# A Fourier-mixer block with FFN: one batch loaded sooner, one W transform moved out of the prologue, and the later shuffles issued by GpSimd

## The edit

1. Batch 8's x load stands after WD 5 in the list, no longer after WD 7.
2. The w_in and w_out loads, and the magnitudes, are spread over more groups; the scales stay in group 5.
3. Batch 9's WD is no longer in the prologue, and its ST and NM stand behind batch 0's XT. The bank rotation starts at 0, not 2.
4. For the images after the first (groups 8 and up, Nyquist 1 and up) GpSimd issues the shuffles, on semaphores `l1_slot_in` and `nyq_l1_slot_in`, and the waits of ScalarE and TensorE go by these.
5. GpSimd's part of the layer-1 splits counts on a semaphore of its own; which engine does which split is still set in the prologue.

```diff
+        if n == PER_IMG - 3:
+            out += [(XL, PER_IMG, 0)]
         if n == PER_IMG - 1:
-            out += [(XL, PER_IMG, 0), (ST, PER_IMG, 0), (NM, PER_IMG, 0), (SS, 0, 0)]
+            out += [(ST, PER_IMG, 0), (NM, PER_IMG, 0), (SS, 0, 0)]
...
-    extra = {1: [(WL, i, 0) for i in range(PIECES)], 2: [(WOL, i, 0) for i in range(PIECES)]}
-    for i in range(4):
-        extra[3 + i // 2] = extra.get(3 + i // 2, []) + [(MG, 2 * i, 0), (MG, 2 * i + 1, 0)]
-    extra[5] = [(SC, 0, 0)]
+    extra = {1: [(WL, 0, 0), (WL, 1, 0)], 2: [(WL, 2, 0), (WL, 3, 0)], 3: [(WOL, 0, 0), (WOL, 1, 0)],
+             4: [(WOL, 2, 0), (WOL, 3, 0)], 5: []}
+    for i in range(8):
+        extra[3 + i // 3] += [(MG, i, 0)]
+    extra[5] += [(SC, 0, 0)]
...
-    out += [(XL, n, 0), (XL, n + 1, 0), (XL, n + 2, 0), (IW, 0, 0), (IW, 0, 1), (AG, 0, 0), (ST, n, 0), (NX, 0, 0)]
-    out += [(XH, 0, 0), (XT, 0, 0), (NM, n, 0), (WD, n, 0), (WD, n, 1)]
+    out += [(XL, n, 0), (XL, n + 1, 0), (XL, n + 2, 0), (IW, 0, 0), (IW, 0, 1), (AG, 0, 0), (NX, 0, 0)]
+    out += [(XH, 0, 0), (XT, 0, 0), (ST, n, 0), (NM, n, 0)]
...
-    pro, _ = give(prologue(), list(range(8)), 2)
+    pro, _ = give(prologue(), list(range(8)), 0)
...
# SyncE
-                if i.kind == SH:
+                if i.kind == SH and i.n < PER_IMG:
                     shuffle(i.n, i.part)
-                if i.kind == NSH:
+                if i.kind == NSH and i.n == 0:
                     nyq_shuffle(i.n)
...
# GpSimd
+            def shuffle(g, half):
+
+                pool.wait_ge(g_evac, g * CCH + 2 * half + 2)
+                if g >= 1:
+                    pool.wait_ge(l1_done, (g - 1) * CCH + 2 * half + 2)
+                for r in range(2):
+                    for j in range(2):
+                        blocks = slice(4 * half + j, 4 * half + j + 3, 2)
+                        pool.dma_start(l1in[r * BS:(r + 1) * BS, blocks],
+                                       gf[j * BS:(j + 1) * BS, 2 * half:2 * half + 2, r]).then_inc(l1_slot_in[half], DMA)
...
             def work(i):
+                if i.kind == SH and i.n >= PER_IMG:
+                    shuffle(i.n, i.part)
+                if i.kind == NSH and i.n >= 1:
+                    nyq_shuffle(i.n)
...
# TensorE, layer 1
-                pe.wait_ge(l1_in[q // 2], (g + 1) * 4 * DMA)
+                if g >= PER_IMG:
+                    pe.wait_ge(l1_slot_in[q // 2], (g + 1 - PER_IMG) * 4 * DMA)
+                else:
+                    pe.wait_ge(l1_in[q // 2], (g + 1) * 4 * DMA)
```

More of the change, by code:

```diff
@@ L304, in metaformer @@
     start = [i.kind for i in PRO].index(SC)
-    LO_ON_POOL = [at for at, i in enumerate(PRO) if i.kind == LO and not start < at <= start + 40 and i.n < PER_IMG - 1]
+    ON_POOL = [(i.n, i.part) for at, i in enumerate(PRO)
+               if i.kind == LO and not start < at <= start + 40 and i.n < PER_IMG - 1]
     def spectrum_rows(n):
@@ L431, in metaformer @@
             "quarters", "win_T", "win_hi_done", "win_lo_done", "wout_step"))
+        l1_slot_in, nyq_l1_slot_in = sems("l1_slot_in"), sem("nyq_l1_slot_in")
         x0_in, x1_early, x1_in = sems("x0_in", TPB), sems("x1_early", PBUF), sems("x1_in", XBUF)
@@ L439, in metaformer @@
         hdft_done, g_hi, g_evac = sem("hdft_done"), sem("g_hi"), sem("g_evac")
-        o1_hi, o1_lo, nyq_g_hi, nyq_o1_hi, nyq_o1_lo = (sem(n) for n in (
-            "o1_hi", "o1_lo", "nyq_g_hi", "nyq_o1_hi", "nyq_o1_lo"))
+        o1_hi, o1_hi_pool, o1_lo, nyq_g_hi, nyq_o1_hi, nyq_o1_lo = (sem(n) for n in (
+            "o1_hi", "o1_hi_pool", "o1_lo", "nyq_g_hi", "nyq_o1_hi", "nyq_o1_lo"))
         l1_done, l1_act, l2_done, relu_done, shrunk = (sem(n) for n in (
@@ L687, in o1_high @@
                 pool.tensor_tensor(l2in[0:PAIR, 0, 2 * q:2 * q + 2, :].rearrange("p n f -> p (n f)"), o1[0:PAIR, q % 2],
-                                   sinv[0:PAIR, 0:1].to_broadcast([PAIR, 2 * FQ]), ALU.mult).then_inc(o1_hi, 1)
+                                   sinv[0:PAIR, 0:1].to_broadcast([PAIR, 2 * FQ]), ALU.mult).then_inc(o1_hi_pool, 1)
             def wout_split(i):
@@ L702, in wout_split, with nyq_shuffle @@
                     pool.tensor_tensor(wout_lo[:, m], wout_raw[:, m], wout_hi[:, m], ALU.subtract).then_inc(wout_step, 1)
+            def shuffle(g, half):
[7 more added lines that the diff above has]
+                                       gf[j * BS:(j + 1) * BS, 2 * half:2 * half + 2, r]).then_inc(l1_slot_in[half], DMA)
+            def nyq_shuffle(i):
+                pool.wait_ge(nyq_g_evac, i + 1)
+                if i >= 1:
+                    pool.wait_ge(nyq_l1_done, i)
+                for r in range(2):
+                    for j in range(2):
+                        pool.dma_start(nyq_l1in[r * BS:(r + 1) * BS, j:j + 7:2],
+                                       nyq_g[j * BS:(j + 1) * BS, :, r]).then_inc(nyq_l1_slot_in, DMA)
             def work(i):
+                if i.kind == SH and i.n >= PER_IMG:
+                    shuffle(i.n, i.part)
+                if i.kind == NSH and i.n >= 1:
+                    nyq_shuffle(i.n)
                 if i.kind == ST:
@@ L716, in work @@
                     rsqrt3(i.n)
-            for at, i in enumerate(PRO):
+            for i in PRO:
                 work(i)
-                if i.kind == LO and at in LO_ON_POOL:
+                if i.kind == LO and (i.n, i.part) in ON_POOL:
                     o1_high(i.n, i.part)
@@ L834, in o1_low @@
             def o1_low(g, q):
-                dve.wait_ge(o1_hi, g * 4 + q + 1)
+                before = sum(at < (g, q) for at in ON_POOL)
+                if (g, q) in ON_POOL:
+                    dve.wait_ge(o1_hi_pool, before + 1)
+                else:
+                    dve.wait_ge(o1_hi, g * 4 + q + 1 - before)
                 hi, lo = (l2in[0:PAIR, i, 2 * q:2 * q + 2, :] for i in range(2))
@@ L1000, in hdft_out @@
             def hdft_out(g, q, bk):
-                if g >= 1:
+                if g > PER_IMG:
+                    act.wait_ge(l1_slot_in[q // 2], (g - PER_IMG) * 4 * DMA)
+                elif g >= 1:
                     act.wait_ge(l1_in[q // 2], g * 4 * DMA)
@@ L1042, in nyq_hdft_out @@
             def nyq_hdft_out(i, bk):
-                if i >= 1:
-                    act.wait_ge(nyq_l1_in, i * 4 * DMA)
+                if i > 1:
+                    act.wait_ge(nyq_l1_slot_in, (i - 1) * 4 * DMA)
+                elif i == 1:
+                    act.wait_ge(nyq_l1_in, 4 * DMA)
                 act.wait_ge(nyq_hdft_done, i + 1)
@@ L1107, in work @@
                     x1_high(i.n)
-            for at, i in enumerate(PRO):
+            for i in PRO:
                 work(i)
-                if i.kind == LO and at not in LO_ON_POOL:
+                if i.kind == LO and (i.n, i.part) not in ON_POOL:
                     o1_high(i.n, i.part)
@@ L1179, in nyq_l1 @@
             def nyq_l1(i, bk):
-                pe.wait_ge(nyq_l1_in, (i + 1) * 4 * DMA)
+                if i >= 1:
+                    pe.wait_ge(nyq_l1_slot_in, i * 4 * DMA)
+                else:
+                    pe.wait_ge(nyq_l1_in, 4 * DMA)
                 for b in range(NB):
```

## The program it belongs to

```python
# x: (4, 64, 64, 384) f32
x = x + conv(ln_c(x))            # layer norm over channels, then:
    xf = rfft2(x, axes=(H, W))               # H 64, W 64
    o1 = gelu(block-diagonal complex product, 8 blocks of 48, + b1)
    o2 = softshrink(block-diagonal complex product + b2, 0.01)
    out = irfft2(o2)
t = tokens(x)
t = t + gelu(ln_t(t) @ w_in.T + b_in) @ w_out.T   # 384 -> 1536 -> 384
```

## The kernel as it stood

| | |
|---|---|
| time, 3 runs | 2111.16, 2112.76, 2113.5 us; median 2112.76 |
| profiled execution | 2115.08 us; span 2113.3 us |
| busy share of the span | TensorE 95%, VectorE 56%, ScalarE 41%, GpSimd 8% |
| TensorE busy in 0 to 200 us | 125.20 us |
| TensorE busy in 400 to 800 us | 396.74 us |
| TensorE busy in 1200 to 1600 us | 388.98 us |
| shuffle DMAs (l1in from gf) | 256 of 96 KB, median 2.6 us from issue to landing |
| transposing DMAs (region_in from x3s) | 64, median 4.1 us from issue to landing |

### Its profile

How to read it: one execution, slowest core, us unless ns; L and a number is a source line. 1 busy time by engine, 2 the same in 40 slices (tenths; PEclk the granted TensorE clock), 3 DMA queues, 4 the chain that set the end, 5 groups by cost and what they waited for, 6 DMA issues and landing times.

```text
span 2113.3 us, 34482 instructions
## 1 busy us (share of the span) xinstructions
PE 2000.8 (95%) x13732; PEld 1116.7 (53%) x13732; DVE 1188.2 (56%) x2370; ACT 856.2 (41%) x1417; POOL 170.7 (8%) x293
## 2 busy tenths in 40 slices
PE   3596999999999999999999999999999999999999
PEld 0474445555555446556555455555555545555554
DVE  6586675556555675555666555555545444545543
ACT  6475453444443444444455334343343222222221
POOL 2235120000000120000010000000000000000000
PEclk8798999999999999999999999999999999999999
DMA  7766363433334563244444244332333222222320
GB/s 253 235 190 174 122 201 96 120 98 94 99 100 114 165 181 84 91 128 113 120 129 133 92 120 124 83 98 83 105 98 90 60 60 60 60 60 60 71 64 31
DMA packets 236429, 235.66 MB, mean 112 GB/s; under 512 B 118233, under 2 KB 227947, under 8 KB 236269
## 3 DMA queue, kind: packets, MB, share of 16 engines
q1 hardware_dynamic: 234644, 233.43, 38.5%
q10 hardware_dynamic: 1624, 0.03, 0.0%
HBM read 106.79 MB, written 75.50 MB: 86 GB/s over the span
## 4 chain that ended last, share of the span: by engine, by line
PE 84%; DMA 4%; DVE 3%; SPq 3%; ACT 3%; issue 2%; POOL 1%; DVEq 0%; ACTq 0%; POOLq 0%
PE bank L1299 33%; PE bank L1311 33%; PE bank L1147 9%; PE bank L1211 4%; PE bank L1137 4%; DMA l1in<-gf 2%; SPq L534 1%; ACT stage_x L982 1%; DMA stage_x<-x_dram 1%; DVE stats L740 1%; POOL rstd L667 1%; DMA region_in<-x3s 1%; SPq L606 1%; SPq L524 1%; DVE y L789 0%
## 5 line engine op out<-in xcount | busy, mean ns | idle before, releaser
L1311 PE MATMUL bank<-wout_hi,region_out 128*128 128x384 f16 x3072 | 815.6, 327 | 1.8 <-DVE x L918 1.8
L1299 PE MATMUL bank<-region_in,win_hi 128*128 128x512 f16 x2304 | 688.6, 381 | 10.6 <-DMA region_in<-x3s 5.0
L1121 ACT ACTIVATE region_out<-bank,bin_sb,down 128x512 f32<-128x512 f32 x384 | 298.3, 777 | 774.2 <-PE bank L1299 771.6
L1311 PE MATMUL bank<-wout_lo,region_out 128*128 128x384 f16 x1536 | 502.1, 327 | 0.0
L1311 PEld LDWEIGHTS bank<-wout_hi,region_out 128*128 128x128 f16 x3072 | 300.9, 98 | 272.0 <-issue 77.1
L1299 PE MATMUL bank<-region_in,win_lo 128*128 128x512 f16 x1152 | 438.3, 380 | 0.0
L909 DVE TENSOR_SCALAR region_out<-region_out,up 128x512 f16<-128x512 f32 x384 | 184.0, 479 | 296.1 <-ACT region_out L1121 296.0
L1299 PEld LDWEIGHTS bank<-region_in,win_hi 128*128 128x128 f16 x2304 | 217.4, 98 | 233.4 <-issue 13.0
L911 DVE SCALAR_TENSOR_TENSOR region_out<-region_out,up 128x512 f16<-128x512 f32 x384 | 288.5, 751 | 13.6
L1311 PEld LDWEIGHTS bank<-wout_lo,region_out 128*128 128x128 f16 x1536 | 150.8, 98 | 90.4 <-issue 1.1
L1299 PEld LDWEIGHTS bank<-region_in,win_lo 128*128 128x128 f16 x1152 | 112.9, 98 | 137.1 <-issue 1.7
(11 more groups left out here) (92 smaller groups left out, 1543.6 us busy)
## 6 DMA issues: line engine op xcount, KB each, us to landing
x<-x_dram SPq DMA_DIRECT2D x34, 768.0 KB, 4.9
spectrum_w<-y SPq DMA_DIRECT2D x32, 768.0 KB, 5.4
cols<-spectrum_w SPq DMA_DIRECT2D x64, 384.0 KB, 4.4
l1in<-gf SPq DMA_DIRECT2D x256, 96.0 KB, 2.6
inverse_h<-y SPq DMA_DIRECT2D x62, 384.0 KB
region_in<-inverse_h SPq DMA_DIRECT2D x62, 384.0 KB
out_dram<-x SPq DMA_DIRECT2D x31, 768.0 KB, 3.6
stage_x<-x_dram SPq DMA_DIRECT2D x29, 768.0 KB, 5.6
```

The costliest lines, as they stand in the source:

```text
L1121: act.activation(h32[m % HBUF], bank[0][:, 0:NT], ACT.Gelu, bias=bin_sb[:, m:m + 1], scale=down[:, 0:1]).then_inc(gelu_done, 1)
L1299: mm = pe.matmul(bank[0][:, 0:NT].rearrange("p (t n) -> p t n", t=TPB), w[:, k, hid], xa[:, s, :, k], start=(i == 0), stop=(i == last))
L1311: mm = pe.matmul(bank[2 + t][:, 0:C], h16[m % HBUF][:, s, t * P:(t + 1) * P], w[:, m], start=(m == 0 and part == 0), stop=(m == MT - 1 and ...
```

## Forecast, written ahead of the run

From 212 us on TensorE was taken as the limit, busy nearly all the time, so only idle time could be won. The terms -1 - 3.8 + 1.8 - 5 + 5 = -3 us gave 2110 us, range 2098 to 2134.

## Measured

Change in run time: +2.2%.

The changed kernel takes 2158.38 us (median of 4 runs, 2156.32 to 2159.23) against 2113.13 us (4 runs, 2111.16 to 2117.89): ratio 1.0218, 95% interval 1.0201 to 1.0235. It is about 45 us slower, outside the range of the forecast. The profiled execution spans 2155.9 us.

A forecast was written before the change was run, and what follows sets the result against it.

The forecast's parts named there:

- the sum for the shuffles: Shuffles in the slots: 5 us gained on TensorE's waits and 5 us lost to GpSimd's issues (- 5 + 5).
- a queue apart from the large loads: Shuffles: it may remove half of TensorE's 11.5 us in 8 waits, some 5 us.
- GpSimd issues more slowly: Before layer-1 products: up to twice as slow, about 1 us per half, perhaps a fifth without slack; at most 9, counted 5.
- The forecast's strongest case on the slow side: Shuffles: GpSimd issues so slowly that half of the 48 halves make TensorE wait 1 us more; about 2131 us.
- 1 us for batch 8: Prologue, batch 8's transform: the x load lands several microseconds sooner; 1 us of gain, 4 at the most.
- 3.8 us at the end of the prologue: Before the first FFN matmul: transposes go out sooner without batch 9's statistics ahead of the x1 normalise; gain about 3.8 us.
- the transform moved into the slots: From 212 us on: the transform leaving the prologue returns on busy TensorE, 2 x 0.88 = about 1.8 us lost.
- GpSimd held the batch: Batch 8 in the prologue: if GpSimd's late statistics held it, the early load gives little.
- the spread of the weight loads: Prologue: it may add 1 us of gain; the scales, closer behind the last magnitude, may take it back.

## Afterwards

### Why the prediction was wrong

The forecast was 2110 us, 3 us faster; the change made the kernel 45 us slower.

**Main cause.** Moving the later shuffles from SyncE to GpSimd took away an order that the kernel needed. SyncE issued each shuffle in its turn, after waiting for its data where they were late (193.3 us in 35 waits), and only then the large loads listed behind it. With the shuffles on GpSimd, those loads start before or beside them, and TensorE waits for the slow landings: 41.2 us for the shuffled tile after the prologue, 11.5 before. With the move of the shuffles alone the kernel took 2155.73 us against 2113.41; with SyncE made to wait at the old places, GpSimd still issuing, it took 2121.68. So 37 of the 45 us are given back by restoring the order.

**The step that failed: the sum for the shuffles.** It had two terms that cancelled: 5 us gained because a queue apart from the large loads shortens the waits, and 5 us lost because GpSimd issues more slowly.
- The first had the wrong sign: instead of 5 us fewer, TensorE waited 29.7 us more for shuffled data. The forecast took a queue of its own to keep a shuffle clear of the large loads; it was the place in SyncE's order that kept them back. For one shuffle the next large load, 2 x 384 KB, was issued 2.6 us after the first of the four parts before, and 0.35 us after it in the changed kernel; the four landed in 3.2 to 4.0 us, then in 5.0 to 8.9, and TensorE waited 5.09 us.
- The second was feared for nothing. An issue took 0.57 us on GpSimd and 0.60 on SyncE. With no other transfer beside it a shuffle landed in about 2.4 us from either engine. Its size did not follow from its own words either: four issues of 0.60 us at twice the time are 2.4 us more for each shuffle, not 1.

The forecast's strongest case on the slow side, about 2131 us, also went by slow issues. (Its own terms give 2129 us with the 5 us gained on the waits, and 2134 without.) It had the right place, TensorE's waits before layer 1, and the wrong mechanism, and so it was too small: single waits were up to 5.4 us, not 1.

**A cost left out: the clock.** The sum counted waits at their own length. Behind a 5.13 us wait the granted clock was 0.50 for about 5 us, so work behind that wait ran at 1.2 GHz instead of 2.4. With the shuffles alone moved, the stage from the first FFN matmul to the end grew by 38.0 us: 28.5 us idle and 9.5 us of longer matmuls, 8.4 of which the time at half the clock accounts for.

**The other terms came out in sum, in part by luck.** The forecast without the shuffles was 3.0 us faster: 1 us for batch 8 and 3.8 us at the end of the prologue, less 1.8 us for the transform moved into the slots. With the whole change but the shuffles on SyncE the kernel took 2110.18 us, 3.2 us faster (ratio 0.9983, 0.9971 to 0.9995). One by one:
- Batch 8 gained more than the 1 us forecast. The two profiles put its transform at 64.97 and 62.94 us, 2.0 us apart, but the changed kernel's profile was already 1.57 us later at an earlier item (VectorE's maximum over the weights of layers 1 and 2, 44.72 and 46.29 us). From that item to the transform it took 20.3 us in the profiles of all three kernels with the old prologue list, and 16.7 to 16.9 in the three with the new one: 3.3 to 3.6 us gained. The forecast feared that GpSimd held the batch. GpSimd began its part 9.8 us after its all-reduce in the three old profiles and 6.9 to 7.0 in the three new ones, though the batch's statistics were ready 3.0 to 4.0 us ahead of it there. So the load did hold the batch before, and the gap behind the all-reduce holds it only now.
- From batch 0's inverse W transform to the first FFN matmul the kernel took 16.53 us (211.41 less 194.88) instead of 19.78 (211.97 less 192.19): 3.25 us gained, with 3.8 forecast. In the two other profiles with the new list it took 17.2 us, a gain of 2.6.
- In between something was lost in the changed kernel's profile: the inverse transform started 2.7 us later than before. With the same prologue list and the shuffles on SyncE it started at 189.31 us, 5.6 us sooner than in the changed kernel. VectorE's wait for the maximum that the weight scales need rose from 1.51 us to 2.7 with the new list, but to 2.6 with the shuffles on SyncE too, so it does not explain this. This part of the prologue differs between executions or programs by more than the effect asked about, and how much the spread of the weight loads gains or costs stays open.
- With the transform moved to the slots and the shuffles on SyncE, the stage from the first FFN matmul on took 1.9 us more (1903.20 us against 1901.33), with 1.8 forecast. But only 0.1 of that is busy time of TensorE, the rest is idle, and its clock was at half for 16.7 us instead of 21.3. So the agreement is in part chance.

**What stays open.** With the order restored by waiting for the landing, the kernel is still 11.5 us slower than with the shuffles on SyncE. The profiles put 2.9 us of it behind the prologue (1906.06 us against 1903.20), where a slower shuffle from GpSimd could still have a part, and 5.8 us into the prologue, whose list is the same. GpSimd issues its first shuffle only after the prologue, at 317.5 us, so its issuing can't be the reason there. What is stays unknown.

### What to carry to other kernels

A queue that waits in order does two things: it delays what stands behind the wait, and it keeps that from competing with what stands in front. Before moving small urgent transfers to a queue of their own, look at which large transfers the old queue issued right behind them, and ask what will start when the engine no longer stops there. Where a trace shows the granted clock halved behind a wait, as here behind one of 5.13 us, price the wait at its length plus the slower work behind it: in this kernel 28.5 us of added idle time brought 9.5 us of longer matmuls.

### What the runs showed of the hardware

Transfers from two queues slow each other as those in one queue do. A shuffle (four parts of 96 KB) issued by GpSimd with a 2 x 384 KB load issued by SyncE 0.35 us behind it landed in 5.0 to 8.9 us, and one issued by SyncE with such a load issued by GpSimd 1.6 us ahead in 7.1 to 7.8 us. With both on SyncE, the load 2.7 us ahead, one landed in 5.5 to 6.1 us in the kernel before. All three had another 2 x 384 KB load 1.3 to 1.4 us ahead; with that one alone a shuffle landed in 3.3 to 4.0 us. The Trainium skill, page "DMA: Bandwidth & Descriptors", section "Queues, rings and completion order", says that each DMA engine takes turns among the queues that have work for it, a packet at a time. These landings agree with engines that both queues share; turns by the packet can't be seen in them.

A queue of its own on GpSimd costs no more per issue (0.57 us against 0.60) nor, undisturbed, to land (about 2.4 us from either). The Trainium skill, page "DMA: Bandwidth & Descriptors", section "Specifications", gives a first-byte latency of about 1 us for GpSimd's path and 0.6 us for SyncE's. In the landings of these 96 KB parts no such difference is seen.
